# LayerNorm statistics in a macaron kernel: seven wide operations for four aggregates, and one root for two

**Profile.** The page is one execution under the profiler, slowest core; times in us unless marked ns, Lnnn a source line. Parts: engine busy times, 40 slices in busy tenths (PEclk is TensorE's granted clock), DMA queues, the critical chain, the costliest instruction groups (busy, mean ns, idle before and its releaser), DMA issues.

```text
span 526.5 us, 7720 instructions
## 1 busy us (share of the span) xinstructions
PE 495.4 (94%) x2657; PEld 292.6 (56%) x2657; DVE 415.4 (79%) x841; ACT 279.3 (53%) x472; POOL 235.7 (45%) x216
## 2 busy tenths in 40 slices
PE   2789988999999999999999999999999999999686
PEld 2346436646584457646574556646584557645444
DVE  4888996897879977997879877997879877787442
ACT  5384871477408671577408671577408671575032
POOL 1232237164733737163733735163733737163422
PEclk9898999999999999999999999999999999999979
DMA  8401000002020022003020112002020011000001
GB/s 294 130 0 43 2 0 2 0 2 42 21 61 2 9 34 81 1 1 42 23 60 1 20 23 81 1 2 41 24 60 1 18 26 42 1 1 21 20 1 42
DMA packets 27240, 16.84 MB, mean 32 GB/s; under 512 B 15264, under 2 KB 26528, under 8 KB 27184
## 3 DMA queue, kind: packets, MB, share of 16 engines
q1 hardware_dynamic: 26368, 15.26, 11.3%
q10 hardware_dynamic: 816, 0.79, 0.5%
HBM read 8.71 MB, written 4.19 MB: 24 GB/s over the span
## 4 chain that ended last, share of the span: by engine, by line
PE 81%; DVE 10%; ACT 3%; issue 3%; DMA 1%; POOL 1%; POOLq 0%; SPq 0%; ACTq 0%; DVEq 0%
PE q L1579 53%; PE dp L1579 25%; PE tp L1484 3%; DVE xc L968 1%; DMA hh<-in_L_ffn_w_gate_dram 1%; DVE h L943 1%; DVE xn L911 1%; POOL hl L432 1%; DVE hs L1025 1%; ACT xc L572 1%; DVE x L954 1%; DVE st_A L883 1%; DVE wmx L1063 0%; ACT sg L596 0%; DVE xl L920 0%
## 5 line engine op out<-in xcount | busy, mean ns | idle before, releaser
L432 POOL TENSOR_TENSOR hl<-h,hh 128x512 f16<-128x512 f32 x96 | 122.3, 1288 | 102.1 <-ACT hh L604 101.4
L943 DVE SCALAR_TENSOR_TENSOR h<-sg,hsm,q 128x512 f32<-128x512 f32 x96 | 70.5, 741 | 33.6 <-PE q L1579 21.4
L968 DVE SCALAR_TENSOR_TENSOR xc<-xi,cw,xc 128x512 f32<-128x512 f32 x96 | 87.1, 922 | 5.0 <-ACT xi L622 4.5
L578 ACT ACTIVATE xh<-tp 128x512 f16<-128x512 f32 x36 | 19.9, 609 | 113.2 <-PE tp L1484 113.2
L596 ACT ACTIVATE sg<-q 128x512 f32<-128x512 f32 x96 | 56.7, 591 | 36.7 <-PE q L1579 36.7
L604 ACT ACTIVATE hh<-h 128x512 f16<-128x512 f32 x96 | 60.1, 628 | 28.5 <-DVE h L943 28.2
L439 POOL TENSOR_TENSOR xcl<-xc,xch 128x512 f16<-128x512 f32 x32 | 40.6, 1278 | 51.7 <-ACT xch L629 51.7
L1579 PE MATMUL dp<-wo,yu 128*128 128x256 f32 x256 | 58.5, 380 | 1.5 <-POOL yu L447 1.5
L1579 PE MATMUL dp<-wd,hl 128*128 128x256 bf16 x384 | 53.4, 275 | 1.7 <-POOL hl L432 1.7
L1579 PE MATMUL dp<-wd,hh 128*128 128x256 bf16 x384 | 53.5, 276 | 0.9 <-ACT hh L604 0.9
L1579 PEld LDWEIGHTS dp<-wo,yu 128*128 128x128 f32 x256 | 47.2, 190 | 9.0 <-POOL yu L447 2.7
(11 more groups left out here) (169 smaller groups left out, 845.1 us busy)
## 6 DMA issues: line engine op xcount, KB each, us to landing
xpre<-in_L_attn_x_dram SPq DMA_DIRECT2D x8, 512.0 KB, 4.6
out_dram<-x SPq DMA_DIRECT2D x16, 256.0 KB, 2.1
xc<-in_L_attn_in_proj_w_dram SPq DMA_DIRECT2D x1, 1024.0 KB, 11.2
hl<-in_L_ffn_w_up_dram ACTq DMA_DIRECT2D x3, 256.0 KB, 6.3
hh<-in_L_ffn_w_gate_dram SPq DMA_DIRECT2D x3, 256.0 KB, 6.9
hh<-in_L_ffn_w_down_dram SPq DMA_DIRECT2D x1, 768.0 KB, 8.5
yu<-n_L_attn_out_proj_w_dram SPq DMA_DIRECT2D x1, 512.0 KB, 3.8
yu<-in_L_attn_x_proj_w_dram SPq DMA_DIRECT2D x1, 256.0 KB, 11.4
```

What stands on the lines that cost most here:

```text
L432: pool.tensor_tensor(HL[g.f][:, c, :], H[:, j, :], HH[g.f][:, c, :], ALU.subtract)\
L578: act.activation(XH[g.f][:, kc, :], tp[kc][:, :], ACT.Copy, scale=XS).then_inc(t_hi[kc], 1)
L943: dve.scalar_tensor_tensor(out=H[:, first % 3, :], in0=SG[:, first % 2, :], scalar=HSM[:, c:c + 1], in1=q[bank][:, :], op0=ALU.mult, op1=A ...
L968: dve.scalar_tensor_tensor(out=XC[s][:, m, :], in0=XI[s][:, m, k:k + TILE], scalar=CW[:, m, k:k + 1], in1=XC[s][:, m, :], op0=ALU.mult, op ...
```

**Old kernel.**

| | us |
|---|---|
| median of the runs | 529.89 |
| profiled execution, its time | 528.34 |
| span of the profile | 526.5 |
| TensorE busy | 495.4 (94%) |
| VectorE busy | 415.4 (79%) |
| GpSimd busy | 235.7 (45%) |
| TensorE busy of the 59 us from 96 to 155 | 59.00 |
| TensorE busy of the 60 us from 0 to 60 | 45.06 |
| TensorE busy of the 29.5 us from 497 on | 20.32 |
| granted clock of TensorE from 60 to 497, and from 497 on | 1.00, 0.88 |

**Task.**

```python
x = x + 0.5 * ffn(layernorm(x), w_gate, w_up, w_down)        # part A of the kernel
x = x + mamba(layernorm(x), ...)                             # part B
x = x + 0.5 * ffn(layernorm(x), w_gate, w_up, w_down)        # part C

def layernorm(x, eps=1e-05):
    m = mean(x, axis=-1); v = var(x, axis=-1)
    return (x - m) / sqrt(v + eps)
def ffn(x, wg, wu, wd):          # int weights / 127, hidden size 768
    return (silu(x @ wg.T) * (x @ wu.T)) @ wd.T
# mamba: in_proj (256 to 2 x 512), causal conv of 4 taps, x_proj, softplus and exp
# for the decay, a scan over the tokens, C_proj, skip, gate with silu(z), out_proj
# x: (2, 2048, 256) f32; out: the same shape
```

**Modification.**

`variance` handles all four blocks of a norm together. It no longer uses `bn_aggr` but works out mean and variance from the two halves of `bn_stats`: three operations on 128x4 (sum and difference of the two means, sum of the two sums of squares), then three (0.5 times the sum, 0.25 times the squared difference, the sum of squares by D plus EPS), then one add. Each of these three levels is followed by a semaphore wait on VectorE. `root` runs once per norm on four columns, and `normalize` waits for it once. One semaphore `ln_step` counts the steps of all norms, and one `rs_ready` the roots.

```diff
-            def root(g, k, part):
-                blocks = slice(2 * part, 2 * part + 2)
-                pool.wait_ge(ve_ready[k], 2 * g.turn(k) + part + 1)
-                pool.tensor_tensor(RS[k][:, blocks], VE[k][:, blocks], NEGH[:, blocks], ALU.pow)\
-                    .then_inc(rs_ready[k], 1)
+            def root(g, k):
+                pool.wait_ge(ln_step, 4 * g.number("norm", k) + 4)
+                pool.tensor_tensor(RS[k][:, :], VE[k][:, :], NEGH[:, 0:NB], ALU.pow).then_inc(rs_ready, 1)
...
-                    if b % 2:
-                        ins.then_inc(st_ready[k], 1)
-            def variance(g, k, parts=(0, 1)):
-                for part in parts:
-                    dve.wait_ge(st_ready[k], 2 * g.turn(k) + part + 1)
-                    for b in (2 * part, 2 * part + 1):
-                        ins = dve.bn_aggr(MV[k][:, b, :], ST[k][:, b, :])
-                    ins.then_inc(mv_ready[k], 1)
-                    dve.wait_ge(mv_ready[k], 2 * g.turn(k) + part + 1)
-                    blocks = slice(2 * part, 2 * part + 2)
-                    dve.tensor_scalar(VE[k][:, blocks], MV[k][:, blocks, 1], EPS, None, ALU.add)\
-                        .then_inc(ve_ready[k], 1)
+                if blocks[-1] == NB - 1:
+                    ins.then_inc(ln_step, 1)
+            def variance(g, k):
+                at = 4 * g.number("norm", k)
+                dve.wait_ge(ln_step, at + 1)
+                dve.tensor_tensor(MV[k][:, :, 0], ST[k][:, :, 1], ST[k][:, :, 4], ALU.add)
+                dve.tensor_tensor(MV[k][:, :, 1], ST[k][:, :, 1], ST[k][:, :, 4], ALU.subtract)
+                dve.tensor_tensor(MV[k][:, :, 2], ST[k][:, :, 2], ST[k][:, :, 5], ALU.add).then_inc(ln_step, 1)
+                dve.wait_ge(ln_step, at + 2)
+                dve.tensor_scalar(MN[k][:, :], MV[k][:, :, 0], 0.5, None, ALU.mult)
+                dve.scalar_tensor_tensor(out=VO[k][:, :], in0=MV[k][:, :, 1], scalar=0.25, in1=MV[k][:, :, 1],
+                                         op0=ALU.mult, op1=ALU.mult)
+                dve.tensor_scalar(VI[k][:, :], MV[k][:, :, 2], 1.0 / D, EPS, ALU.mult, ALU.add)\
+                    .then_inc(ln_step, 1)
+                dve.wait_ge(ln_step, at + 3)
+                dve.tensor_tensor(VE[k][:, :], VO[k][:, :], VI[k][:, :], ALU.add).then_inc(ln_step, 1)
...
+                    dve.wait_ge(rs_ready, g.number("norm", k, 1))
                 for b in blocks:
-                    if b % 2 == 0:
-                        dve.wait_ge(rs_ready[k], 2 * g.turn(k) + b // 2 + 1)
-                    ins = dve.tensor_scalar(XN[:, b, :], src[:, b, :], MV[k][:, b, 0:1],
+                    ins = dve.tensor_scalar(XN[:, b, :], src[:, b, :], MN[k][:, b:b + 1],
                                             RS[k][:, b:b + 1], ALU.subtract, ALU.mult)
```

More of the change, by code:

```diff
@@ L163, in number @@
         return NUMBER[family, part, self.h - back] + more
-    def turn(self, kind):
-        return self.h - 1 if kind == "C" else self.h + 1
     def index(self, more=0):
@@ L234, in macaron @@
         BB = sb("bb", [P, TILE])
-        ST, MV, VE, RS = ({k: sb(f"{name}_{k}", [P, NB, *w]) for k in ("A", "Bnext", "C")}
-                          for name, w in (("st", [6]), ("mv", [2]), ("ve", []), ("rs", [])))
+        ST, MV, MN, VO, VI, VE, RS = ({k: sb(f"{name}_{k}", [P, NB, *w]) for k in ("A", "Bnext", "C")}
+                                      for name, w in (("st", [6]), ("mv", [3]), ("mn", []), ("vo", []),
+                                                      ("vi", []), ("ve", []), ("rs", [])))
         NEGH = sb("negh", [P, NB])
@@ L332, in macaron @@
         res_done = sem("res_done")
-        st_ready, mv_ready, ve_ready, rs_ready = ({k: sem(f"{name}_{k}") for k in ("A", "Bnext", "C")}
-                                                  for name in ("st_ready", "mv_ready", "ve_ready", "rs_ready"))
+        ln_step, rs_ready = sem("ln_step"), sem("rs_ready")
         negh_ready = sem("negh_ready")
@@ L453, in half @@
                 if C:
-                    root(g, "C", 0)
-                    root(g, "C", 1)
+                    root(g, "C")
                 if A and g.h > 0:
-                    root(g, "A", 0)
-                    root(g, "A", 1)
+                    root(g, "A")
                 if B:
@@ L475, in half @@
                 if A:
-                    root(g, "Bnext", 0)
-                    root(g, "Bnext", 1)
+                    root(g, "Bnext")
             before, start, late, last = Half(-1), Half(0), Half(LAST - 1), Half(LAST)
             pool.wait_ge(negh_ready, 1)
[L481 to L484, removed]
+            root(before, "A")
+            root(start, "A")
             hidden_low(before, "A", (0,))
@@ L487, in _ @@
             hidden_low(before, "A", (1, 2, 3, 4, 5))
-            root(before, "Bnext", 0)
-            root(before, "Bnext", 1)
+            root(before, "Bnext")
             conv_low(start, (0, 1, 2, 3))
@@ L492, in _ @@
             gate_y(start, (0, 1, 2, 3))
-            root(start, "Bnext", 0)
-            root(start, "Bnext", 1)
+            root(start, "Bnext")
             for h in range(1, LAST - 1):
                 half(Half(h))
-            root(late, "C", 0)
-            root(late, "C", 1)
+            root(late, "C")
             conv_low(late, (0,))
@@ L505, in _ @@
             gate_y(late, (0, 1, 2, 3))
-            root(last, "C", 0)
-            root(last, "C", 1)
+            root(last, "C")
             hidden_low(last, "C", (0, 1, 2, 3, 4, 5))
```

**Forecast.** The prediction took TensorE to bound the kernel and added 0.4 us at the last norm and 0.3 at the first of part B to 529.9, giving 530.6 us, range 529.0 to 532.9.

**Outcome.** The edit cost 0.7% of the run time.

The changed kernel takes 533.44 us (median of 20 runs, 531.18 to 536.05) against 529.80 us for the one before (median of 20, 528.15 to 531.97). The ratio is 1.007 with a 95% interval of 1.0055 to 1.0086. The difference of the medians is 3.64 us, and the forecast was 0.7 us.

The account below looks back on a forecast made before the run.

Parts of the forecast that it names:

- TensorE bounds the kernel and GpSimd's saving is worth nothing: Whole kernel: TensorE never idle in middle half steps; GpSimd saves about 0.67 us per norm, but no chain passes through it.
- Each level of the variance costs 0.33 us, and the last add to the root 0.25: Way from last statistics to `xn`: two levels of three operations, 0.66 us, then last add to root 0.25, as before.
- The root and its signal take 0.80 us, as before: End of the way to `xn`: root and signal 0.80 us, making 1.71 us in all, 0.4 later than before.
- 0.4 and 0.3 us at the two norms that TensorE waits for: Last norm pays 0.4 us; first norm of part B perhaps 0.3, as VectorE's own work hides a part.
- The middle half steps have room, as `xl` ends before the products that read it: Middle half steps: a norm may come about half a microsecond late at no cost; `xl` still ends before 156.97.
- The way to a slower kernel, levels of 0.6 us and `xl` late for its products in seven half steps, 534.7 us: Norm 0.95 us late, `xl` misses products by about 0.4 in seven half steps, 1 us at each of two exposed norms.

Follow-up runs that it names:

- the old C: Changed variance and single root for norms A and Bnext, those of before for C, in the code of the kernel before; 531.38 us, ratio 1.0027.
- the old Bnext: Changed variance and single root for norms A and C, those of before for Bnext, in the code of the kernel before; 530.82 us, ratio 1.0032.

**Why the prediction was wrong.**

The main cause of the slowdown from 529.80 to 533.44 us is that each norm's way from its variance to the normalized `xn` grew from 1.31 to 2.06 us, and that two such norms, Bnext (the input of part B) and then C, follow each other on VectorE in every half step, as one turn of the kernel's loop is called. Together they bring the second one 1.47 us late, which is more than the 1.29 us of room ahead of its transposes. Five half steps take 59.16 us instead of 58.83 and the one before them 59.08, 1.9 us in all. Another 1.6 us is paid where TensorE waits for a norm anyway: 0.86 at the last norm and 0.75 at the first of part B. With only the root put back in halves, the half step was 58.84 us and the kernel took 531.13 us; with only the norm Bnext put back, 58.84 us and 530.82 us. With only the root merged and nothing else changed, C's `xn` was 1.09 us late, the half step 58.83 us and the time 531.27.

- **TensorE bounds the kernel and GpSimd's saving is worth nothing.** Right: GpSimd was busy 8.2 us less, and the time rose. The saving itself was put at 0.67 us per norm, the price of one root on two columns; it is 0.34, as the root that is left takes longer.
- **Each level of the variance costs 0.33 us, and the last add to the root 0.25.** Right: 0.35 and 0.24. The estimate left out that the first operation now waits for the last statistics, 0.12 us more.
- **The root and its signal take 0.80 us, as before.** This term of the sum was mis-sized. That price was of a root on two columns; one on four took 1.01 us against 0.69, and 1.12 with its signal. The second root had been hidden behind the first blocks of `xn`, so merging it put its cost on the path. The delay from the variance to `xn`, forecast at 0.4 us, was 0.75.
- **0.4 and 0.3 us at the two norms that TensorE waits for.** Right in place, too small in size: 0.86 at the last and 0.75 at the first of part B. Of the 0.46 and 0.45 us that were missing, 0.32 is the wider root. The work of VectorE that was to hide a part at the first (an operation of 0.75 us) was over 0.49 us before `xn` could start.
- **The middle half steps have room, as `xl` ends before the products that read it.** This is the step that failed. Here `xn` is the normalized input, which TensorE transposes, and `xl` the remainder of its rounding, which the products read. The forecast put the room at about half a microsecond and the cost at nothing. The check itself held: `xl` ended 0.67 us later than before, counted from Bnext's transposes, and those products still started on time (3.37 us after the start of these transposes, 3.30 before, and the 0.07 is what the transposes lost); one weight load behind them waited 0.19 us for `xl`, at no cost. But it looked at one reader of one norm. Behind `xl`, VectorE's fixed list goes on with the residual, the statistics and the variance of the next norm, C; the delay isn't absorbed there but passed on (0.66 us), and C adds its own 0.82. With C's norm changed and Bnext's not, C's first `xn` was 0.82 us late and nothing was lost; the other way round it was 0.66 us late and a half step lost 0.07; with both 1.47 us and 0.33.
- **The way to a slower kernel, levels of 0.6 us and `xl` late for its products in seven half steps, 534.7 us.** Wrong in mechanism, near in size by luck: the half steps did lose, by 0.33 and not 0.4 us, but mostly through C's transposes and with levels of 0.35 us.

The range ended at 532.9 us and the time is 533.44; 7 of the 20 runs lie inside it. With the root at its measured price alone, the sum would have gone from 0.7 to about 1.3 us and stayed in the range, and with the two norms at their measured 1.6 us too; it took the added delays of the half steps to leave it. TensorE's clock can have added up to about half a microsecond: at a mean granted clock of 0.985 and above the medians are 532.75 and 529.69 us.

The Trainium skill says in Perfetto Trace Analysis, section Optimizing Scalar/DVE Operations: "If Scalar/Vector aren't saturated, but are causing bubbles on other engines, breaking up instructions may allow work to be completed sooner." The runs agree, here with an operation of GpSimd: in the changed kernel, two roots of 0.69 us, the second under the first blocks of `xn`, gave back 2.3 us over one of 1.01, though they keep GpSimd busy longer.

**What to carry to other kernels.**

Where small operations stand between a producer and a waiting engine, merging them can save busy time and lengthen the way to the first result. Price the merged operation at its new width, and count what the second one had been hidden behind. Room has to be followed along the engine's own list to the next reader: a delay that one consumer absorbs travels behind it on an engine with fixed order, and two that fit alone may not fit together.

**What the runs showed of the hardware.**

- GpSimd's power on 128 rows takes 0.69 to 0.70 us for two columns and 1.01 for four, in the means of every profile but one (0.74 for norm A with the root in halves): 0.16 us per column more, where VectorE's small operations took 0.15 to 0.17 us on four columns and 0.17 on two.
- On VectorE a small operation that waits for the one before it starts 0.19 to 0.20 us after the start of that one, and one that doesn't wait 0.07 to 0.09 us after it: the three levels of the variance began at 152.08, 152.43 and 152.78 us in the kernel after.
- A matmul row that is busy all the time can hide a wait. In the 59 us from 155 to 214 the matmuls were busy 59.00 us both before and after, though a half step had become 0.33 us longer. The waits stood in the row of the weight loads, from 90 to 455 us of the kernel after (us in total, times, longest):

```profile
PEld tp L1472 <- DVE xn L899: 2.5, 6, 0.5
```

The kernel with the root in halves has no such wait. The Trainium skill, in Trainium Kernel Development and Optimization, section Performance Expectations, calls matmul busy time "a bad metric for how close a kernel is to roofline, because matmuls are pipelined". These traces agree as far as they go: the same 59.00 us of busy time stands for two half steps of different length.

- One VectorE scan took 2.25 us instead of 1.27 in two of the six profiles (of before and of the root merged alone), both times at about 315 us, and the half step lost 1.1 us. Why isn't known; it isn't tied to the change.
- The last small operation on `ia` near 71 us took 1.18 us instead of 0.16 in the profiles with the root in halves and with the old C, and the way to the first half step was 1.0 us longer there. It is in no sum above, and why isn't known.
- Eight transposes near 14 us took 1.10 us in some profiles and 1.97 in others. The kernels with the old Bnext and with the old C have the same work up to 45 us, and the one had the quick and the other the slow ones. So this too varies between executions; between these two, the last statistics ahead of part B started at 47.01 and 48.07 us.
